# The next image's table rows are made one unit earlier within a phase, and stored ahead of the residual

## The edit

Three engines take the next image's rows one unit earlier in each phase, and the store queue takes the table stores ahead of the residual's store and load. TensorE runs `make_y` ahead of the second unit's transposes, ScalarE evicts y ahead of the second unit's `keep`, and VectorE adds the bias row (`yp`) ahead of the third unit's interpolation. No instruction is added or left out.

```diff
@@ sync, image/phase @@
                         sp.dma_start(xr[:], ...).then_inc(s_xr, 16)
+                    if after:
+                        sp.wait_ge(s_yp, START + a + 1)
+                        for q in range(CROWS):
+                            rows = ds((CROWS * w + q) * W, W)
+                            src = yp[0:W, q, :].rearrange("p (g c) -> p g c", g=GROUPS)
+                            for half in halves(tables[b + 1]):
+                                sp.dma_start(half[rows, :, :], src).then_inc(s_table, 16)
                     if first:
                         sp.wait_ge(s_res, START + SUMS * b)
...
-                    if after:
-                        sp.wait_ge(s_yp, START + a + 1)
-                        for q in range(CROWS):
...
@@ scalar, image/phase @@
                         output(c - 1, CROWS * (w - 1) + (b - 1) * H)
-                    keep(n, g, 1)
                     if after:
                         act.wait_ge(s_yc, START + a + 1)
...
+                    keep(n, g, 1)
                     if before:
                         act.wait_ge(s_xr, START + 16 * (c + 1))
@@ tensor, image/phase @@
                         project(a - 1, c - 1, after)
-                    turn_samples(n, g, 1)
                     if after:
                         make_y(a, c, before)
+                    turn_samples(n, g, 1)
                     turn_samples(n, g, 2)
@@ vector, image/phase @@
                     interpolate(n, g, 1)
-                    interpolate(n, g, 2)
-                    if not first:
-                        residual(1 - g, 2 * (i if g else i - 1), SUMS * b + w - 1)
                     if after:
                         dve.wait_ge(s_yq, START + a + 1)
                         dve.wait_ge(s_table, START + 16 * TSTORES * a)
                         dve.tensor_tensor(yp[0:W, :, :], ...).then_inc(s_yp, 1)
+                    interpolate(n, g, 2)
+                    if not first:
+                        residual(1 - g, 2 * (i if g else i - 1), SUMS * b + w - 1)
```

## The program it belongs to

```python
x = x + _L0_conv_ref(_gn(x), w_init, b_init, w_off, b_off, w_dw, b_dw, w_pw, b_pw)
x = x + _L1_conv_ref(_gn(x), W_in, conv_w, conv_b, W_out)
...
# in _L0_conv_ref, for each group g, xi being y's channels of that group
offsets = conv_same(xi, w_off[g], b_off[g])
sampled = sample_with_offsets(xi, offsets, K)   # wa*Ia + wb*Ib + wc*Ic + wd*Id
h = depthwise_same(sampled, w_dw[g], b_dw[g])
outs.append(conv_same(h, w_pw[g], b_pw[g]))
```

## Baseline

| | |
|---|---|
| measured time | 13787.64 us |
| profiled execution, its own time | 13782.27 us |
| its span | 13780.6 us |
| PE busy | 10208.1 us (74%) |
| DVE busy | 9813.7 us (71%) |
| ACT busy | 2412.4 us (18%) |
| POOL busy | 9880.6 us (72%) |
| POOL, 10,368 gathers (L683), busy | 9845.5 us, 950 ns each |
| POOL, idle ahead of gathers with no releaser shown | 3222.2 us, the longest 22.8 us |

### Its profile

How to read it: one execution, slowest core, us unless ns; L and a number is a source line. 1 busy time by engine, 2 the same in 40 slices (tenths; PEclk the granted TensorE clock), 3 DMA queues, 4 the chain that set the end, 5 groups by cost and what they waited for, 6 DMA issues and landing times. The chain is left out here.

```text
span 13780.6 us, 156838 instructions
## 1 busy us (share of the span) xinstructions
PE 10208.1 (74%) x53463; PEld 6089.9 (44%) x53463; DVE 9813.7 (71%) x8958; ACT 2412.4 (18%) x5247; POOL 9880.6 (72%) x10420
## 2 busy tenths in 40 slices
PE   5666666666777777777777787777777777777689
PEld 3333333333444444444444444444444444444447
DVE  4666666666777777777677777777777777777765
ACT  1111111111111111111111111211111111111124
POOL 3777777777777777777777777777777777777740
PEclk8787888888888888888888888888888888888889
DMA  6444444444444444444444444444433333333321
GB/s 198 134 131 133 135 133 133 131 133 131 126 131 132 131 134 131 133 131 133 123 134 131 133 134 131 132 131 133 131 117 119 121 119 121 120 122 119 121 81 43
DMA packets 1089533, 1753.51 MB, mean 127 GB/s; under 512 B 498608, under 2 KB 727344, under 8 KB 1088304
## 3 DMA queue, kind: packets, MB, share of 16 engines
q0 software_dynamic: 503040, 1378.50, 32.5%
q1 hardware_dynamic: 510768, 307.91, 7.9%
q10 hardware_dynamic: 75648, 66.08, 1.4%
HBM read 1561.68 MB, written 190.02 MB: 127 GB/s over the span
## 5 line engine op out<-in xcount | busy, mean ns | idle before, releaser
L683 POOL DMA_INDIRECT b_corners<-table,b_idx x10368 | 9845.5, 950 | 3259.3 <-issue 3222.2
L1019 DVE TENSOR_REDUCE b_samp<-b_corners 128x1152 f32<-128x4608 f32 x576 | 4657.0, 8085 | 667.9 <-PE b_ptr L834 613.2
L850 PE MATMUL b_pcv<-b_st,held_wf 128*64 128x380 f32 (+1 forms) x28416 | 4507.4, 478 | 0.0
L1014 DVE TENSOR_TENSOR b_corners<-b_corners,b_pwt 128x4608 f32<-128x4608 f32 x576 | 2852.1, 4952 | 1319.8 <-DMA b_corners<-table,b_idx 1254.5
L834 PE MATMUL b_ptr<-held_ident,b_samp 128*128 128x128 f32 x5184 | 1151.2, 373 | 3406.6 <-DVE b_samp L1019 3338.3
L850 PEld LDWEIGHTS b_pcv<-b_st,held_wf 128*64 128x64 f32 x28416 | 2006.1, 137 | 2477.1 <-issue 2476.5
L834 PEld LDWEIGHTS b_ptr<-held_ident,b_samp 128*128 128x128 f32 x5184 | 782.6, 186 | 3813.2 <-issue 2016.4
L702 ACT ACTIVATE b_st<-b_ptr 128x384 f32<-128x384 f32 x1728 | 820.9, 489 | 8260.9 <-PE b_ptr L834 8210.8
L844 PE MATMUL b_pcv<-b_st,held_wf 128*128 128x380 f32 (+2 forms) x3552 | 1207.7, 496 | 33.0 <-DVE b_x L1028 15.6
L1057 DVE TENSOR_SCALAR b_u<-b_xb,held_cw 128x192 f32<-128x192 f32 x576 | 190.2, 330 | 1177.2 <-ACT b_sz L723 1172.5
L844 PEld LDWEIGHTS b_pcv<-b_st,held_wf 128*128 128x128 f32 x3552 | 688.5, 198 | 469.6 <-issue 61.9
(11 more groups left out here) (119 smaller groups left out, 5065.7 us busy)
## 6 DMA issues: line engine op xcount, KB each, us to landing
b_corners<-table,b_idx POOLq DMA_INDIRECT x10368
b_ywin<-y_t SPq DMA_DIRECT2D x97, 576.0 KB
table<-b_yp SPq DMA_DIRECT2D x576, 96.0 KB
b_xres<-x_t SPq DMA_DIRECT2D x192, 192.0 KB
x_t<-b_x SPq DMA_DIRECT2D x192, 192.0 KB, 2.0
b_xa<-x_t SPq DMA_DIRECT2D x144, 192.0 KB, 4.2
y_t<-b_ych ACTq DMA_DIRECT2D x144, 192.0 KB, 2.3
b_xr<-x_t SPq DMA_DIRECT2D x144, 192.0 KB, 2.8
```

Source lines behind the costliest of these rows:

```text
L683: pool.indirect_dma_start(out=corners[q][:, t, :], out_offset=None, in_=rows, in_offset=bass.IndirectOffsetOnAxis(ap=idx[g][:, q, t:t + 1] ...
L850: mm = pe.matmul(dst[h * CG:(h + 1) * CG, :, cols], held.wf[:, g, 4 * h + j, 3 * dy + dx, :], src, start=False, stop=a == len(order) - 1 a ...
L1014: dve.tensor_tensor(v, v, bc(wt[g][:, q, :, :, :].rearrange("p t x y -> p (t x y)").unsqueeze(2), [P, 4 * SLOTS, CG]), ALU.mult).then_inc( ...
L1019: dve.tensor_reduce(samp[:], corners[q][:].rearrange("p t (k c) -> p t c k", k=4), AXIS.X, ALU.add).then_inc(s_samp[g][q], 1)
```

## A guess before measuring

GpSimd's gathers were taken to bound the main stage; 14.3 us earlier at three boundaries (43 us at most), about 3 us lost at each, gave 38 us saved and 13,750 us, range 13,737 to 13,766.

## Measured

The edit hardly moved the run time (-0.33%).

The kernel takes 13742.02 us (median of 8 runs, 13734.20 to 13748.24), against 13787.55 us before, measured beside it (median of 8, 13785.01 to 13790.09). The ratio is 0.9967, 95% interval 0.9956 to 0.9977: 45.5 us less, with an interval from 32 to 61 us.

A forecast was written before the change was run, and what follows sets the result against it.

The forecast's parts named there:

- GpSimd bounds the main stage, and only these gaps can be won: Main stage: GpSimd issues 10,368 gathers nearly back to back; inside an image it is never idle for anything else.
- short gaps: GpSimd's gathers on the page before: 9845.5 us of work and 3222.2 us of gaps, 1.26 us for each gather.
- The two products of `make_y` end near 6733: TensorE ahead of image 2: products of 2.77 and 2.24 us, no longer behind the transposes; sums end at 6731.73.
- the gathers start 14.3 us earlier at each of three boundaries: Between images: addition ends near 6733.8, gathers start near 6738.4; 43 us at most over the three boundaries.
- From the end of the addition to the first gather it takes 4.6 us: Image boundary: issue and landing of the table stores take 4.6 us after the addition, which before ended at 6748.08.
- About 3 us are lost again at the first gather of an image's second block: Second block's first gather: buffer freed at 6879.13, slack 9 us; overrun by 5 us, less some 2 us.
- The 11 to 14 us forecast as kept per boundary: Each image boundary: 14.3 us gained, about 3 us lost in the second block; sum 38 us.
- Elsewhere the new order is worth nothing: Inside images, away from the boundaries: the new order should gain nothing, as GpSimd is never idle for anything else there.
- TensorE's transposes come up to 5 us later, within VectorE's waits: TensorE inside images: transposes up to 5 us later, fitting within VectorE's waits, so costing nothing.
- the strongest way to the other side: 141 other phases: later transposes hold VectorE's sums half a microsecond each, 70 us, near 13,820 us; slower by over 0.2%: 0.04.

## Looking back

### Why the prediction was right

The main cause of the gain is the one forecast: GpSimd, which sets the pace of the main stage, used to stand still for 22.8, 21.5 and 21.9 us between images, until the last rows of the next image's whole table had been added, stored and landed. Now it stands still for 3.9, 6.5 and 6.7 us. With the new order in the last phase of each image alone the kernel took 13743.46 us; with it everywhere but there, 13785.40 us, the time of before. The profile shows no releaser for these gaps. That they are the wait for the table follows from the kernel with the table's stores alone put back, where they are 22 us again, and from their ends: at all three boundaries, before and after, the gathers start 2.65 to 3.75 us behind the issue of the table's last stores.

- *GpSimd bounds the main stage, and only these gaps can be won.* Right. Its idle time ahead of gathers fell by 44.6 us, of which 3.0 us belong to the wait ahead of the very first gather; the last gather of all starts 40.1 us earlier, and the profiled execution is 38.9 us shorter (13782.27 to 13743.35). The medians give 45.5 us. The 6.6 us between are scatter: the profiled execution before is shorter than all eight that were timed (13785.01 to 13790.09), and the changed kernel's runs lie 14 us apart. One reading was loose and harmless: the 3222.2 us that the prediction calls short gaps hold the three long ones too, and without them a gather takes 1.25 us and not 1.26.
- *The two products of `make_y` end near 6733, 1.3 us behind VectorE's sums of the second unit; the addition waits for them, and the gathers start 14.3 us earlier at each of three boundaries.* (By its own rows, 6732.98 and 0.67 us, the sum gives 14.4.) It was 14.96 and 15.22 us at the second and third boundary. There the size is right, and the order of the two events is not: the products took 3.2 us in place of 5.0 us and were ready 0.8 us ahead of the sums, so the sums alone set the start. At the first boundary it was 18.88 us: the estimate was worked out at the second and carried over. The gap was 1.3 us longer there before (22.8 against 21.5 us), and after the change the sums end 2.5 us before the last gather ends, where at the second boundary they end 1.3 us behind it; a slower landing of the stores takes 1.2 us of this back. The prediction had no term for that.
- *From the end of the addition to the first gather it takes 4.6 us.* Right at two boundaries: 6717.80 to 6722.47 is 4.67 us at the second, of which 1.99 us is the issue of four stores and 2.65 us lie between the last issue and the gather; 4.81 us at the third. At the first it is 5.84 us (6.14 us before), with 3.75 us behind the last issue; why it is longer there stays open. The Trainium skill (Perfetto Trace Analysis, section "DMA Instruction — HWDGE (DVE, Sync)") says that the profiled window of such a transfer leaves the movement out, and that the update of the semaphore can come surprisingly late where the target is HBM. That the gather starts 2.65 us behind the last issue agrees with the first; how much of it is a late update, no run shows.
- *About 3 us are lost again at the first gather of an image's second block, whose buffer VectorE's sum frees with 9 us to spare.* Right in kind and nearly in size, for two images of three. Before, that sum ended at 6879.13 and the gather started at 6888.03, 8.9 us later. Now the gather starts at 6861.53 right behind the sum, which ends at 6860.72, after a wait of 3.9 us, 3.6 over the usual gap; image 1 shows the same. Image 3, which makes no rows for a next one, escapes narrowly: its sum ends at 10119.97 and the gather starts at 10120.95 without a wait. In the kernel with the new order in the last phase alone, image 3 stands still there too, 0.94 us in place of the usual 0.30. That its lighter work is why it escapes was not tried. The 11 to 14 us forecast as kept per boundary came out as 15.3, 11.3 and 15.2 us: 41.8 us in all against a forecast sum of 38.
- *Elsewhere the new order is worth nothing.* Right: with the new order in all phases but the last of each image the kernel took 13785.40 us, 0.9999 of before. With the whole change VectorE's waits for gathers fell from 1254.5 to 1060.4 us; the gaps account for the gain without that.
- *TensorE's transposes come up to 5 us later, within VectorE's waits; the strongest way to the other side was that they hold up VectorE's sums in every phase.* Neither happened, and the delay of up to 5 us was not there: ahead of image 2 the transposes still start 0.13 us behind the sums that they read. The products went into the 3.89 us for which TensorE had stood waiting for these sums. In the whole trace VectorE's waits for transposes are 633.5 us, 613.2 us before. The danger lay close by, in a step that the prediction took in passing, that the products are no longer behind the transposes. With the products and ScalarE's eviction put back, and addition and stores left early, VectorE waited 1006.2 us for products, GpSimd stood idle ahead of gathers for 373.1 us more than before, and the kernel took 14157.82 us, 368.3 us more than before. A delay of 7.0 us in each phase is more than VectorE can spare in images 1 and 2.
- *Which parts are needed.* The prediction counted on all of them moving and did not say what one is worth. With the addition alone put back the kernel took 13785.83 us, with the stores alone put back 13785.81 us: either undoes the gain entirely. With the products and the eviction put back the first boundary's gap was 9.2 us, so part of the gain was there, and the waits inside images 1 and 2 took far more than that away. ScalarE's eviction was not put back by itself, so whether its place matters is not shown.

### What to carry to other kernels

When an engine works back to back, look for the few places where it is not: three gaps of 22 us among 10,368 gathers held all the time that was won, and the mean busy share doesn't show them. To let an "all of it has landed" wait end earlier, move every link that ends in it: products, addition and place in the store queue. The addition or the stores left behind returned the whole gain here. The products left behind cost 368 us, because the early addition then waits for them in VectorE's order and holds up all that stands behind it. Then look for the next wait that the earlier start runs into: here it was a buffer freed 3.6 us too late.

### What was not expected of the hardware

The products ran faster at their new place. These are their groups, before and then after (busy us, mean ns of one, idle before):

```profile
L863 PE MATMUL b_pxz<-b_xna,held_wi 128*128 128x192 f32 x1152 | 380.8, 507 | 0.0
L871 PE MATMUL b_po<-held_wi,b_xna 128*96 128x256 f32 x1152 | 314.3, 421 | 0.0
```

```profile
L871 PE MATMUL b_po<-held_wi,b_xna 128*96 128x256 f32 x1152 | 272.8, 380 | 0.0
L863 PE MATMUL b_pxz<-b_xna,held_wi 128*128 128x192 f32 x1152 | 214.2, 330 | 0.0
```

The stretches of the two traces that hold the products ahead of image 2, before and then after (us from the start; length; busy us and instructions of PE, of TensorE's weight loads, of DVE, ACT and POOL; granted TensorE clock as a share of 2.4 GHz; DMA share; GB/s):

```profile
6733.40:6738.30 4.90, 4.84 (x18) 3.94 (x16) 4.78 (x2) 1.70 (x5) 0.00 (x0) 0.66 0.02 8
```

```profile
6713.10:6716.50 3.40, 3.29 (x19) 2.54 (x17) 3.40 (x1) 1.32 (x3) 2.23 (x3) 1.00 0.65 205
```

Before, TensorE had stood idle for 3.89 us waiting for the second unit's sums; behind them it turned the samples at a mean granted clock of 0.97 (6731.0 to 6733.4) and made the products at 0.66, between its two levels of 1.2 and 2.4 GHz. After, the products follow the convolution and the projection with hardly a pause, at 1.00. Their place decides it: with the products put back, and the addition and the stores left early, they took 509 and 412 ns in the mean and 0.66 was granted again; with the addition alone put back they took 329 and 379 ns, at 1.00.

TensorE's busy time fell by 259.1 us, of which the two products are 208.1 us, and none of it shows in the time. With the new order in all phases but the last, TensorE was busy for 9948.1 us, and the kernel took 13785.40 us; with it in the last phase alone, TensorE was busy for 10198.9 us, near the 10208.1 us of before, and the kernel took 13743.46 us.
